# A layer normalisation moved to ScalarE, and expert routing done pair by pair inside the attention loop

**Trace summary.** How to read it: one execution, slowest core, us unless ns; L and a number is a source line. 1 busy time by engine, 2 the same in 40 slices (tenths; PEclk the granted TensorE clock), 3 DMA queues, 4 the chain that set the end, 5 groups by cost and what they waited for, 6 DMA issues and landing times. The chain is left out here.

```text
span 1034.5 us, 27527 instructions
## 1 busy us (share of the span) xinstructions
PE 851.7 (82%) x8550; PEld 677.9 (66%) x8551; DVE 719.7 (70%) x1700; ACT 523.0 (51%) x1088; POOL 437.5 (42%) x560
## 2 busy tenths in 40 slices
PE   0648888888887799699999999999999971079995
PEld 0425555555555477489999999999998871046663
DVE  3648999999997577488878778888887743034442
ACT  1325666666665455276666666666666520023331
POOL 2436666666677222333333333333333413724443
PEclk9869999999999799799999999999999965579998
DMA  5675555555554200000000000000000011222221
GB/s 167 199 164 127 136 136 136 136 136 136 136 139 146 66 0 0 6 11 6 7 7 5 5 5 7 5 5 5 5 2 1 16 68 46 102 65 70 68 67 28
DMA packets 111130, 66.44 MB, mean 64 GB/s; under 512 B 77401, under 2 KB 106844, under 8 KB 110960
## 3 DMA queue, kind: packets, MB, share of 16 engines
q1 hardware_dynamic: 107584, 59.55, 22.6%
q0 software_dynamic: 2784, 6.33, 1.7%
q10 hardware_dynamic: 720, 0.00, 0.0%
HBM read 54.38 MB, written 11.93 MB: 64 GB/s over the span
## 5 line engine op out<-in xcount | busy, mean ns | idle before, releaser
L515 POOL TENSOR_TENSOR b_t<-b_t,rden 128x480 f32<-128x480 f32 x128 | 125.1, 987 | 271.4 <-DVE rden L1194 271.4
L487 POOL TENSOR_TENSOR b_t<-b_t,mx 128x480 f32<-128x480 f32 x128 | 126.1, 986 | 89.5 <-DVE mx L1225 89.1
L964 ACT ACTIVATE b_t<-b_t 128x480 f32<-128x480 f32 x128 | 77.6, 606 | 81.0 <-POOL b_t L487 80.8
L1029 ACT COPY prT<-bank 120x512 f32<-120x512 f32 x128 | 69.0, 590 | 93.9 <-PE bank L762 93.9
L1349 DVE TENSOR_TENSOR b_t<-bank,mx 128x480 f32<-128x480 f32 x128 | 84.2, 658 | 12.8
L1222 DVE TENSOR_TENSOR b_t<-bank,w_t 128x480 f32<-128x480 f32 x128 | 83.5, 653 | 13.6 <-PE bank L618 13.3
L958 ACT COPY prT<-bank 120x512 f32<-120x512 f32 x128 | 71.2, 582 | 32.1 <-PE bank L629 32.0
L1225 DVE TENSOR_REDUCE mx<-b_t 128x4 f32<-128x480 f32 x128 | 83.6, 653 | 4.4
L1346 DVE TENSOR_REDUCE mx<-bank 128x4 f32<-128x480 f32 x128 | 83.1, 649 | 2.7 <-PE bank L743 2.7
L1189 DVE TENSOR_REDUCE den<-b_t 128x4 f32<-128x480 f32 x128 | 82.3, 643 | 2.6 <-ACT b_t L1035 0.5
L1477 DVE TENSOR_TENSOR work<-bank,b_t 128x512 f32<-128x512 f32 x39 | 27.0, 692 | 81.7 <-PE bank L902 81.7
(11 more groups left out here) (211 smaller groups left out, 2044.8 us busy)
## 6 DMA issues: line engine op xcount, KB each, us to landing
w_t<-in_fside_Bx16xSxS SPq DMA_DIRECT2D x128, 240.0 KB, 2.8
sorted_rows<-blank SPq DMA_DIRECT2D x1, 5031.0 KB, 21.9
ctx_tok<-in_ctx SPq DMA_DIRECT2D x64, 60.0 KB, 1.9
work<-sorted_rows SPq DMA_DIRECT2D x39, 65.0 KB, 1.8
work<-sorted_rows SPq DMA_DIRECT2D x39, 64.0 KB, 1.9
rec<-in_x SPq DMA_DIRECT2D x32, 64.0 KB, 2.3
w_t<-in_L_ffn_W SPq DMA_DIRECT2D x1, 2048.0 KB, 8.9
b_t<-in_L_ffn_b SPq DMA_DIRECT2D x1, 2048.0 KB, 7.0
```

The lines of the kernel that those rows point to most:

```text
L487: pool.tensor_tensor(s, s, mx[:, par, HB * j:HB * j + HB].unsqueeze(2).to_broadcast([L, HB, S]), ALU.subtract).then_inc(a["shifted"], 1)
L515: pool.tensor_tensor(p, p, rden[:, par, HB * j:HB * j + HB].unsqueeze(2).to_broadcast([L, HB, S]), ALU.mult).then_inc(s["normed"], 1)
L964: act.activation(p, p, ACT.Exp).then_inc(a["exp"], 1)
```

**Old kernel.**

| what | value |
|---|---|
| time, median of 3 runs | 1036.69 us (1032.86 to 1038.27) |
| the profiled execution: time, and its span | 1036.23 us, 1034.5 us |
| busy over the span: TensorE, VectorE, ScalarE, GpSimd | 851.7, 719.7, 523.0, 437.5 us |
| first attention, 100 to 340 us: TensorE, VectorE, ScalarE, GpSimd busy | 200.74, 216.56, 146.99, 166.94 us of 240 |
| second attention, 480 to 740 us: the same | 260.00, 209.08, 173.56, 84.64 us of 260 |
| end of it and routing, 808 to 909 us: the same | 42.01, 35.75, 17.07, 44.83 us of 101 |
| experts, 909 to 1034 us: the same | 107.36, 52.08, 33.69, 45.84 us of 125 |

**Reference program.**

```python
x = x + tanh(g_xattn[0]) * xattn0(layernorm(x), ctx, ctx, mask, bias)   # 16 heads of 8
x = x + tanh(g_ffn[0])   * ternary_ffn(layernorm(x))
x = x + tanh(g_xattn[1]) * xattn1(layernorm(x), ctx)                    # 16 heads of 64
x = x + tanh(g_ffn[1])   * moe(layernorm(x))

def moe(x):                                   # 8 experts, top 1
    probs = softmax(x_flat @ w_gate + b_gate)
    route_p, route_idx = max(probs), argmax(probs)
    h = relu(x_flat @ W1[e] + b1[e]);  y = h @ W2[e] + b2[e]
    return y[route_idx, arange(n)] * route_p
```

**Modification.** In the first attention, VectorE's normalisation of x becomes one ScalarE activation with a scale and a shift per row; GpSimd makes the shift (minus the mean times the inverse deviation) with two more small operations. Routing moves into the second attention's loop and is done for two sequences at a time. Rows of the sorted buffer are handed out in pages of 128, each page to the expert that has filled its last one, so that no total has to be known first. Each record carries its expert's number, and the table of the blocks' experts is read back from the sorted buffer. Inside the hardware loop the records of a pair are first copied to a fixed tile, which the scatter reads. The iterations of the loop go up to `it = 36`, so that the last pairs are routed.

```diff
 # first attention, ScalarE (VectorE's normalise() is taken out)
+            def normalise0(k, par):
+                act.wait_ge(a["rstd"], 4 * k + 4)
+                at_least(act, a["xcT_pe"], k - 1)
+                act.activation(xn[:, par, :], xs[:, bass.ds(k, 1), :].rearrange("l o d -> l (o d)"), ACT.Identity,
+                               bias=shift0[:, par:par + 1], scale=rstd[:, par:par + 1]).then_inc(a["ln"], 1)
...
                     exponent(2)
+                if live(fur, B):
+                    normalise0(fur, npar)
 # SyncE, second attention
-            with sp.Fori(1, B // 2) as pair:
-                load_ctx(pair * 2, 0)
-                load_ctx(pair * 2 + 1, 1)
+            def stage_rows(pair, pp):
+                sp.wait_ge(ro["gate"], pair * 4 + 4)
+                sp.dma_start(stage[:, pp, :, :], rec[:, bass.ds(pair * 2, 2), :]).then_inc(staged_in[pp], 16)
+            AHEAD = 6
+            for n in range(1, STAGED[0] + AHEAD):
+                load_ctx(n * 2, 0)
+                load_ctx(n * 2 + 1, 1)
+            loads = B // 2 - STAGED[0] - AHEAD
+            with sp.Fori(0, loads // 2) as turn:
+                for k in range(2):
+                    n = turn * 2 + (STAGED[0] + AHEAD + k)
+                    load_ctx(n * 2, 0)
+                    load_ctx(n * 2 + 1, 1)
+                    stage_rows(turn * 2 + (STAGED[0] + k), (STAGED[0] + k) % 2)
...
+                sp.dma_start(block_e[:], sorted_blocks[:, 0, EXPERT:REC].rearrange("j c -> c j").bitcast(I32)).then_inc(blocks_in, 16)
 # GpSimd, second attention
+            def route_scale(k, par):
+                pool.wait_ge(ro["stats"], 2 * k + 2)
+                at_least(pool, ro["xn"], 2 * k - 2)
+                r, m, v = r_rstd[:, par:par + 1], r_shift[:, par:par + 1], r_mv[:, par, :]
+                pool.tensor_tensor(r, v[:, 1:2], powers[:, 2:3], ALU.add).then_inc(ro["rstd"], 1)
+                pool.tensor_tensor(m, zero[:], v[:, 0:1], ALU.subtract).then_inc(ro["rstd"], 1)
...
+            def route_pages(pair, use, pp):
+                for n in range(2):
+                    at_least(pool, placed[1 - pp][n], use * 16 + pp * 16)
+                pool.wait_ge(ro["ranks"], pair * 3 + 3)
+                pool.tensor_tensor(there, here, onehot[:, pp, 0, :], ALU.add).then_inc(ro["seen"], 1)
...
+                pool.tensor_tensor(g_new[:], g_new[:], g_pages[:].to_broadcast([L, E]), ALU.add).then_inc(ro["page"], 1)
+                after(7)
+                pool.tensor_tensor(g_step[:], g_new[:], g_base[:], ALU.subtract).then_inc(ro["page"], 1)
...
+                if isinstance(pair, int):
+                    pool.wait_ge(ro["gate"], 2 * k + 4)
+                else:
+                    pool.wait_ge(staged_in[pp], use * 16 + pp * 16)
+                pool.tensor_tensor(g_hold[:, 1:2], powers[:, 0:1], powers[:, 0:1], ALU.add).then_inc(ro["page"], 1)
+                for n in range(2):
+                    row = rec[:, k + n, :] if isinstance(pair, int) else stage[:, pp, n, :]
+                    pool.indirect_dma_start(out=sorted_rows,
+                                            out_offset=bass.IndirectOffsetOnAxis(ap=place[:, pp, n:n + 1], axis=0),
+                                            in_=row, in_offset=None, bounds_check=BLOCKS * 128 - 1, oob_is_err=False
+                                            ).then_inc(placed[pp][n], 16)
             def attn1(it, turn, slot):
+                par, old, pair = slot % 2, it - 2, turn * 2 + slot // 2 - 3
+                if live(it, B):
+                    scale_probs(it, par, 0, c)
+                    scale_probs(it, par, 1, c)
+                if live(old, B):
+                    route_scale(old, par)
+                if live(it, B):
+                    scale_probs(it, par, 2, c)
+                    scale_probs(it, par, 3, c)
+                if par == 0 and live(pair, B // 2):
+                    route_pages(pair, turn - 2 + slot // 2, 1 - slot // 2)
...
-            for b in range(B):
-                pool.indirect_dma_start(out=sorted_rows, out_offset=bass.IndirectOffsetOnAxis(ap=place[:, b:b + 1], axis=0),
 # TensorE, second attention, behind the projection of sequence it - 2 into bank 7
+                if par == 1 and live(pick, B // 2):
+                    pe.wait_ge(ro["xT"], pick * 2 + 2)
+                    at_least(pe, c["x"], capped(old, B))
+                    for n in range(2):
+                        mm = pe.matmul(bank[7][:, 128 + n * E:128 + n * E + E], r_rowT[:, n, :], w_gate_t[:],
+                                       start=(n == 0), stop=(n == 1), skip_group_check=True)
+                    mm.then_inc(ro["l_pe"], 1)
+                if par == 0 and live(rank, B // 2):
+                    pe.wait_ge(ro["pick"], rank * 5 + 5)
...
+                    pe.matmul(b_[:, 128:128 + 2 * E].rearrange("p (n e) -> p n e", n=2), before_bf[:], mine,
+                              start=True, stop=False, skip_group_check=True)
...
+                    if par == 1 and live(pick, B // 2):
+                        pe.wait_ge(ro["lg"], pick + 1)
+                    if par == 0 and live(rank, B // 2):
+                        pe.wait_ge(ro["ranks"], rank * 3 + 3)
                     project(1, bank[7], 0, L, S, c["k_pe"])
...
+                if live(norm, B):
+                    pe.wait_ge(ro["xn"], 2 * norm + 1)
...
+                    pe.transpose(bank[7][:, L + S:2 * L + S], r_xn[:, npar, :], ident[:]).then_inc(ro["xT_pe"], 1)
 # ScalarE, second attention: behind copy_probs(1), and ahead of the copy to xcT_hi
+                    for row in (r_xn[:, npar, :], rec[:, bass.ds(norm, 1), 0:D].rearrange("l o d -> l (o d)")):
+                        act.activation(row, xs[:, bass.ds(norm, 1), :].rearrange("l o d -> l (o d)"), ACT.Identity,
+                                       bias=r_shift[:, npar:npar + 1], scale=r_rstd[:, npar:npar + 1]).then_inc(ro["xn"], 1)
...
+                    act.copy(r_rowT[:, npar, :], bank[7][:, L + S:2 * L + S]).then_inc(ro["xT"], 1)
 # VectorE, second attention: behind the residual add of sequence it - 2
+                    dve.bn_stats(r_stats[:], seq_rows(old)).then_inc(ro["stats"], 1)
+                if par == 1 and live(pick, B // 2):
+                    pick_expert(pick, here)
+                if par == 0 and live(rank, B // 2):
+                    gates_of(rank)
...
+            def pick_expert(pair, pp):
+                dve.tensor_tensor(r_lg[:], bank[7][:, 128:128 + 2 * E].rearrange("l (n e) -> l n e", n=2),
+                                  bg_bc[:].unsqueeze(1).to_broadcast([L, 2, E]), ALU.add).then_inc(ro["lg"], 1)
...
+            def gates_of(pair):
+                dve.wait_ge(ro["ranks_pe"], pair + 1)
+                dve.tensor_copy(ranks[:], ahead).then_inc(ro["ranks"], 1)
...
```

More of the change, by code:

```diff
@@ L61, in staged, with staged_quads @@
         body(it, it // 2, it % 2)
-def staged_quads(eng, n, body, ahead):
-    turns = (n - ahead) // 4
-    for it in range(-ahead, 4):
+def staged_quads(eng, n, body, ahead, behind):
+    first, last = -(-behind // 4), (n - ahead) // 4
+    for it in range(-ahead, 4 * first):
         body(it, it // 4, it % 4)
-    with eng.Fori(1, turns) as turn:
+    with eng.Fori(first, last) as turn:
         for k in range(4):
             body(turn * 4 + k, turn, k)
-    for it in range(4 * turns, n + 2):
+    for it in range(4 * last, n + behind):
         body(it, it // 4, it % 4)
@@ L238, in build @@
-        block_e = sb("block_e", [1, BLOCKS], I32)
-        place = sb("place", [L, B], I32)
+        block_e = sb("block_e", [1, BLOCKS], I32)
+        scratch = proj_t[:, 0:4 * D]
+        rowT = scratch[:, 0:2 * D].rearrange("p (a l) -> p a l", a=2)
+        y2 = scratch[:, 2 * D:4 * D].rearrange("p (a d) -> p a d", a=2)
+        r_stats = sb("r_stats", [L, 6])
+        r_mv = sb("r_mv", [L, 2, 2])
+        r_rstd = sb("r_rstd", [L, 2])
+        r_shift = sb("r_shift", [L, 2])
+        r_xn = sb("r_xn", [L, 2, D])
@@ new lines, in build @@
+        r_rowT = sb("r_rowT", [D, 2, L])
+        r_lg = sb("r_lg", [L, 2, E])
+        r_best = sb("r_best", [L, 2])
+        r_below = sb("r_below", [L, 2, E])
+        r_key = sb("r_key", [L, 2, E])
+        r_top = sb("r_top", [L, 2])
+        r_exp = sb("r_exp", [L, 2, E])
+        r_sum = sb("r_sum", [L, 2])
+        r_inv = sb("r_inv", [L, 2])
+        falling = sb("falling", [L, E])
+        onehot = sb("onehot", [L, 2, 2, E], BF16)
+        seen = sb("seen", [L, 2, E], BF16)
+        ranks = sb("ranks", [L, 2, E])
@@ new lines, in build @@
+        c128 = sb("c128", [L, E])
+        zero = sb("zero", [L, 1])
+        g_full = sb("g_full", [L, 2, E])
+        g_over = sb("g_over", [L, 2, E])
+        g_off = sb("g_off", [L, E])
+        g_base = sb("g_base", [L, E])
+        g_pages = sb("g_pages", [L, 1])
+        g_scan = [sb(f"g_scan{n}", [L, 4 + E]) for n in range(3)]
+        g_inc = sb("g_inc", [L, E])
+        g_new = sb("g_new", [L, E])
```

(183 more changed lines are left out.)

203 lines of the change are left out of this document (77 added, 126 removed).

**Effect.** Change in run time: +4.8%.

The changed kernel took 1086.13 us (median of 4 runs, 1082.45 to 1086.75) against 1035.18 us before: 1.0483 of the time before, with a 95% interval of 1.0444 to 1.0522. The profiled execution took 1082.45 us, with a span of 1080.7 us.

| stretch | before, us | after, us | difference |
|---|---|---|---|
| start to the first score matmul of the second attention | 443.4 | 452.6 | +9.2 |
| from there to the last residual add of the second attention | 388.0 | 471.2 | +83.2 |
| from there to the first transpose of an expert's rows | 79.5 | 32.6 | -46.9 |
| from there to the end | 123.6 | 124.3 | +0.7 |

The account below looks back on a forecast made before the run. VectorE was taken to hold the first attention and TensorE the second. The terms, -18 - 43 + 24 + 45, summed to +8 us, shaded slightly to 1042 us, range 1002 to 1066.

Parts of the forecast that it names:

- four terms: Whole kernel: -18 us first attention, -43 us routing behind the loop, +24 us extra loop work, +45 us GpSimd's copy stalls.
- 5 us for each of 9 pairs, 45 us: Second attention's loop: GpSimd's wait for the staged copy, two scatters and one scaling stall each pair, 45 us added.
- 18 us off the first attention: First attention, held by VectorE: moving its 25 us of normalisation to ScalarE saves 18 us, other engines being nearly as long.
- 43 us off the routing: Between second attention and experts: only the last pairs' chains, about 35 us, stay behind the loop, saving 43 us.
- 24 us for the extra work in the loop: Second attention, held by TensorE: transposes, small matmuls and waiting for VectorE's rank reads add 0.75 us per sequence, 24 us.
- The other way out, about 1000 us: Second attention's loop: copy lands in time or TensorE's slack hides its wait, 45 us vanish; faster overall given chance 0.38.

**Why the prediction was right in its direction and wrong in its size.**

The prediction was 1042 us, within 1002 to 1066; measured were 1086 us. Slower was right. Two of its four terms held, one was too small, and one had the wrong sign. The terms summed to +8 us and the span grew by 46 us: of the 38 us between, 27 lie in the first attention (18 us off forecast, 9.2 us on measured) and 16 in the wait for a copy (45 us forecast, 60.7 measured).

**Main cause: a copy that stood in line behind an unrelated load.** Inside the loop, GpSimd has to wait for a copy of a pair's records before it scatters them, and has to scatter them before it scales the next probabilities. SyncE issued that copy behind a context load that TensorE frees only at the end of its next sequence. The prediction named this mechanism and priced it at 5 us for each of 9 pairs, 45 us. With only the order on SyncE turned round, the copy ahead of the loads, the kernel took 1027.2 us instead of 1086.1 us: the wait cost 58.9 us. The loop of the second attention, with the same instructions, went from 471.2 to 410.5 us, 6.7 us for each of the 9 pairs.

**Why 6.7 and not 5 us.** TensorE's wait was sized almost rightly: 48.6 us in nine stalls, 5.4 us each. What was left out comes behind it. In the stall at 574 us TensorE resumes with the granted clock at 0.50 for 4.5 us, where it had been at 1.00, and its first eight transposes take 2.12 us, where eight took 1.09 us in the kernel before. With the copy put ahead of the loads TensorE's idle time in the loop fell by 44.5 us, 4.9 us per pair, and its busy time for the same matmuls by 16.2 us, 1.8 us per pair. A stall was priced as its wait alone.

**The failed step: 18 us off the first attention.** The prediction said that VectorE held that stage, that its normalisation was 25 us in all, and that with the other engines nearly as long 18 us would come off. The first attention ended later instead: with ScalarE's normalisation as the only change, the kernel was 9.5 us slower (ratio 1.0084, 1.0064 to 1.0104). By the busy share alone VectorE was indeed the stage's limit, 186 of 200 us, but a ring of waits through all engines was about as long: maxima on VectorE, subtraction on GpSimd, second exponential on ScalarE, then, behind it in ScalarE's order, the copy of the last transposed probabilities of the sequence before, TensorE's last group, and the next scores for VectorE. VectorE's 0.8 us of relief turned into 0.8 us of waiting for TensorE. Beyond that the change lengthened the ring: GpSimd's small operations between its first two subtractions take 1.04 us instead of 0.82 us, and VectorE's aggregation now begins 0.17 us after the statistics that it reads and not 0.05 us. The clock took its part, too: over 20 sequences in the middle of the stage (172.0 us before, 181.3 us with the normalisation on ScalarE) three took 10.2 us instead of 8.6, about 4.9 us in all, and in each of these the granted clock was 0.50 for some 3 us, where the same stretch had been at 1.00 before. The other 4.4 of these 9.3 us fit the longer ring; how they are shared between GpSimd's operations and VectorE's aggregation was not measured.

That the ring held the stage once VectorE was relieved is shown, not only argued. With ScalarE's normalisation and that one copy put ahead of the second exponential, the kernel took 1013.1 us instead of 1045.8 us. The same exchange in the kernel before, with the normalisation left on VectorE, gave 1027.5 us. So the move off VectorE costs 9.5 us while the ring is closed and gives 14.4 us (1027.5 to 1013.1) once it is cut. The 18 us came near to that, but for a kernel that this was not.

**43 us off the routing: right.** From the last residual add to the first transpose of an expert's rows the time fell from 79.5 to 32.6 us, by 46.9 us. The page arithmetic ran as estimated, about 0.2 us for an operation of GpSimd and three left-over pairs one after the other.

**24 us for the extra work in the loop: right.** With the copy ahead of the loads the loop of the second attention took 410.5 us against 388.0 us before, 22.5 us more. TensorE's own busy time accounts for 14.1 us of it (397.94 against 383.85 us), and the rest is idleness.

**The other way out, about 1000 us, did not come.** It was to come if the copy landed in time. Even with the copy in time, 1027.2 us were measured: the 27 us between are those of the first attention, 18 us off forecast and 9.5 us on measured. No run joined the copy put ahead with the exchange on ScalarE.

In sum, by the runs, from 1036.3 to 1086.1 us: +9.5 us for the normalisation on ScalarE, +58.9 us for the wait for the copy, and -18.6 us for the rest of the routing (1027.2 against 1045.8 us).

**What to carry to other kernels.**

SyncE issued its transfers here in the order of its program, the copy at 572.79 us only behind the load that was freed at 571.75 us. So a transfer that another engine waits for must not stand behind one whose buffer comes free later, and the cost of such a wait is what the waiting engine holds up, the clock of TensorE included (here 1.8 of 6.7 us per stall). An engine that is busy for 93% of a stage need not be alone in setting its pace. Before work is moved off it, follow one wait round the ring of engines; if the ring is as long as the engine's own work, relief turns into idleness until the ring is cut, here by the order of two instructions on an engine that had time to spare.

**What the hardware showed beside that.**

The normalisation of 128x128 on VectorE took 795 ns in the first attention of the kernel before, and 352 ns on average in the two stages behind it. The Trainium skill, "SBUF — State Buffer", section "Who interferes with whom", says that a VectorE operation of this kind can need a port that it shares with GpSimd and then waits until GpSimd's instruction is over. The trace of the kernel before agrees. The same instruction of the first attention, without GpSimd and beside it:

```profile
34.15 0.35 DVE L1209 TENSOR_SCALAR xn<-rec,mv,rstd 128x128 f32<-128x128 f32 x1 [1.06 <-POOL rstd L460]
...
207.65 0.99 POOL L500 TENSOR_TENSOR proj_t<-kt,own_head 128x480 f32<-128x480 f32 x1
207.92 0.80 DVE L1209 TENSOR_SCALAR xn<-rec,mv,rstd 128x128 f32 x1
```

At 34.15 us GpSimd is idle, and the normalisation takes 0.35 us, as the one ahead of it does. The 30 behind it all begin while GpSimd is in its 128x480 multiplication (L500), take 0.79 to 0.90 us, and end 0.08 us after it. In the second attention the one that began inside such a multiplication of GpSimd, at 462.80 us, took 0.87 us, and those beside an idle GpSimd 0.34 to 0.35 us. So over half of the 795 ns that the change moved off VectorE was waiting for GpSimd. The 128x128 activation on ScalarE that took its place was 478 ns.

The granted clock fell within one stall: 1.00 before, 0.50 for the 4.5 us after 5.50 us without a matmul. Averaged over the loop that made 0.95 instead of 1.00.
